# Causal attention of eight cores: four rounds of four heads become eight pieces of four heads by half of the queries, with TensorE's order in a table

**Trace summary.** One profiled execution on the slowest core, in us unless ns is written; L12 is line 12 of the kernel. 1 busy time (PEld: TensorE's weight loads), 2 busy tenths in 40 slices (PEclk: granted clock), 3 DMA queues, 4 the chain that ended last, 5 costly groups with the idle time before them and its releaser, 6 DMA issues. The chain is left out here.

```text
span 956.0 us, 14429 instructions; the slowest of 8 cores (948.6 to 956.2 us)
## 1 busy us (share of the span) xinstructions
PE 728.0 (76%) x5068; PEld 414.7 (43%) x5068; DVE 614.0 (64%) x1220; ACT 417.6 (44%) x825; POOL 412.4 (43%) x348
## 2 busy tenths in 40 slices
PE   4477777777879998868978898867556676878776
PEld 1011355554323332336766476643222333665465
DVE  4599554644798772177745575457899967646523
ACT  4532123322125656536653476336533413644552
POOL 3275302303002222259912786031797818904821
PEclk9589877977999999989989799989688879999888
DMA  6872000006620000011110011001455411100110
GB/s 175 234 184 69 11 1 23 11 1 136 154 78 8 1 2 2 1 64 24 36 24 11 1 36 35 13 17 46 162 191 170 139 52 23 35 13 12 23 24 12
DMA packets 18502, 53.85 MB, mean 56 GB/s; under 512 B 3983, under 2 KB 6415, under 8 KB 17263
## 3 DMA queue, kind: packets, MB, share of 16 engines
q1 hardware_dynamic: 18431, 52.93, 20.2%
HBM read 44.00 MB, written 1.64 MB: 48 GB/s over the span
## 5 line engine op out<-in xcount | busy, mean ns | idle before, releaser
L1692 DVE TENSOR_REDUCE causal_peak_parts<-psum 128x1 f32<-128x512 f32 (+3 forms) x152 | 91.6, 654 | 16.2 <-PE psum L1520 8.8
L2462 POOL TENSOR_TENSOR arena<-arena,w_minus_half 128x16 f32<-128x16 f32 x27 | 78.5, 2908 | 34.6 <-DVE arena L2315 34.6
L1643 ACT ACTIVATE arena<-psum 128x512 f32<-128x512 f32 (+1 forms) x152 | 74.4, 602 | 42.8 <-PE psum L1551 38.1
L1463 POOL TENSOR_SCALAR_AFFINE_SELECT arena<-arena 128x128 f32<-128x128 f32 (+2 forms) x88 | 30.0, 344 | 126.4 <-ACT arena L1643 123.2
L1010 POOL TENSOR_TENSOR arena<-arena 128x1024 f32<-128x1024 f32 (+1 forms) x33 | 74.9, 2287 | 21.1 <-POOLq L709 11.8
L2205 ACT ACTIVATE arena<-psum,arena 128x128 f32<-128x128 f32 x208 | 56.5, 384 | 56.5 <-DVE arena L2331 56.5
L1951 PE MATMUL psum<-weights_layers,arena 128*128 128x512 f32 x108 | 59.7, 680 | 16.2 <-DVE arena L2304 8.8
L1517 PE MATMUL psum<-arena 128*128 128x512 bf16 (+3 forms) x192 | 54.8, 329 | 8.3 <-DVE causal_peak_parts L1692 6.5
L1005 ACT ACTIVATE psum<-arena,weights_later 128x1024 f32<-128x1024 f32 x32 | 35.7, 1119 | 56.0 <-DVE arena L1046 56.0
L2457 POOL TENSOR_TENSOR arena<-arena 128x1024 f32<-128x1024 f32 x23 | 54.2, 2355 | 7.9 <-DVE arena L2304 7.9
L1551 PE MATMUL psum<-arena 128*128 128x512 bf16 (+3 forms) x192 | 51.1, 332 | 8.2 <-ACT arena L1643 5.8
(11 more groups left out here) (365 smaller groups left out, 1742.2 us busy)
## 6 DMA issues: line engine op xcount, KB each, us to landing
arena<-scan_rows_large SPq DMA_DIRECT2D x32, 512.0 KB, 4.4
arena<-scan_rows_small SPq DMA_DIRECT2D x32, 256.0 KB, 5.1
arena<-arena SPq DMA_DIRECT2D x54, 130.0 KB, 2.4
arena<-in_c_pads SPq DMA_DIRECT2D x4, 896.0 KB
arena<-causal_parts SPq DMA_DIRECT2D x18, 192.0 KB
weights_layers<-in_pack_layers SPq DMA_DIRECT2D x1, 3378.0 KB, 20.8
weights_later<-in_pack_later SPq DMA_DIRECT2D x1, 2094.5 KB, 11.2
causal_parts<-arena SPq DMA_DIRECT2D x6, 192.0 KB, 6.1
```

Of the source, the lines that this page charges most:

```text
L1643: act.activation(probs_of(r, kt)[:, heads[0]:heads[0] + len(heads), lo:hi], place, ACT.Exp, scale=SCALE).then_inc(probs.sem, 1)
L1692: dve.tensor_reduce(part[:, heads[0]:heads[0] + len(heads), qt, half:half + 1].rearrange("p h a -> p (h a)"), place[:, 0:len(heads) * size ...
L2462: pool.tensor_tensor(RN[:, s4, :], SS[:, s4, :], k.minus_half[:, 0:2 * HEADS], ALU.pow).then_inc(rn_in.sem, 1)
```

**Old kernel.**

| | us |
|---|---|
| median of three runs | 957.39 (957.18 to 960.71) |
| the profiled execution's own time | 958.07 |
| span of its slowest core | 956.2 |
| TensorE, VectorE, ScalarE, GpSimd busy | 728.0, 614.0, 417.6, 412.4 |
| clock granted to TensorE, mean of each core | 0.890 to 0.902 |

**Task.**

```python
def _L1_attn_a_ref(x, WQ, WK, WV, WO):
    NUM_HEADS = 16
    D_K = D_MODEL // NUM_HEADS
    ...
    mask = jnp.where(jnp.triu(jnp.ones((S, S), dtype=bool), k=1), -jnp.inf, 0.0).astype(x.dtype)
    ...
    Q, K, V = (heads(WQ), heads(WK), heads(WV))
    score = jnp.einsum('bhqd,bhkd->bhqk', Q, K) / jnp.sqrt(jnp.asarray(D_K, x.dtype))
    score = score + mask
    score = score - jnp.max(score, axis=-1, keepdims=True)
    score = jnp.exp(score)
    score = score / jnp.sum(score, axis=-1, keepdims=True)
    out = jnp.einsum('bhqk,bhkd->bhqd', score, V)
    out = out.transpose(0, 2, 1, 3).reshape(B, S, E)
    return out @ WO
...
x = x + _L1_attn_a_ref(_layernorm(x, axis=-1), L1_attn_a_WQ, L1_attn_a_WK, L1_attn_a_WV, L1_attn_a_WO)
```

**Modification.** The unit of work becomes a piece: four heads by one half (512) of the queries, eight pieces in all, the earlier half of a group before the later one. A piece of the earlier half has 11 score steps and 11 units of exponentials, one of the later half 27 and 27; there are 152 and 152 in all, as there were. The maxima's transpose, split and DMA are done for each piece, and so are the copy out of the result and its normalisation. A turn stands one score step behind the next piece's first, a "normal" of a piece three pieces later. TensorE's whole order is a string of 380 letters: p a pick, r a ring step (score, turn, normal, back, out), s a unit of exponentials, v the values of one key tile for one half. The picks of the later half of the queries stand in the string, among the first scores, and ScalarE alone empties them. The values keep their ones column beside them and are no longer copied for each round; a value matmul has 9 weight columns instead of 32, at the same four strips, and the two banks are cleared once. Q and K are stored in halves, so that there are 12 writes and 9 loads of a group where there were 6 and 6.

```diff
+CAUSAL_CHUNKS = ((0, (0,)), (0, (1,)), (1, (0,)), (1, (1,)), (2, (0,)), (2, (1,)), (3, (0,)), (3, (1,)))
+CAUSAL_LEAD, CAUSAL_BEHIND, CAUSAL_NORMAL, CAUSAL_OUTS = 1, 3, 7, 5
+CAUSAL_ORDER = (
+    "rrrprprprrrpprpprprrrrrrrrrrrssrrsssrrsrrvrrrsrrrsrssrrrrrsvrrrrrrvrrvrssrsrsrsrsvrsrsrssrvsrrssrsrssrrsrssrrv"
+    "rrvrssrsrrssrsrrsrvrsrrvrsrssrssrrsrrvsvvrssrrssrrsrrvrsvrssrvssrrsrvrssrrssrrssrsrsrssrsrrvsrrrvrsrsrrsssrrsv"
+    "rrsrvrrsssvsrsrsvrsrsvvrsrrrsssrrsrssrsrsvrvssrrvrssrvrsrsrssrsrrssrsrrssrsrvrsrrsrssrvrsrsrsrvrrssrvssrsvssvv"
+    "ssvssrssvsssvssvssrsvsssvsssvsssvssssssssvvvvrrrrr")
...
-    V = k.arena6[:, 0:TOK].rearrange("p (r j c) -> p r j c", r=ROUNDS, j=TPB)
-    VS = k.zpart(0).rearrange("p j (h e) -> p j h e", h=IN)
...
+    V = scratch[:, 2 * SEQ:2 * SEQ + TPB * HEADS * (HD + 1)].rearrange("p (j n e) -> p j n e", j=TPB, e=HD + 1)
...
-    kept = nc.dram_tensor("causal_parts", (2, GROUPS, PARTS, IN * HD, SEQ), BF16).ap()
+    kept = nc.dram_tensor("causal_parts", (2, GROUPS, HALVES, PARTS, HD * IN, BANK), BF16).ap()
...
+        def spot(hh, t):
+
+            return t // BANK * IN * BANK + hh * BANK + t % BANK
...
-            return PICKS[n][2] % 2 == 0
+            return n >= len(PICKS) // 2 or PICKS[n][2] % 2 == 0
...
-        scoring = [("score", i) for i in range(N1)]
-        LEAD = 12
-        SHORT = N1 + 1
-        soon = [("soon", i) for i in range(LEAD)]
-
-        NORMAL_AT = 16
-
-        def ring_steps(r):
-
-            steps = []
-            if r + 1 < ROUNDS:
-                ahead = soon if r + 2 < ROUNDS else []
-                steps = scoring[LEAD:] + ahead[0:2] + [("turn", 0)] + ahead[2:]
-            if r:
-                steps = steps[0:NORMAL_AT] + NORMAL + steps[NORMAL_AT:]
-            return steps
...
+        ring = []
+        for c in range(N):
+            body = [("score", c, i) for i in range(len(first_units[c]))]
+            if c:
+                body[CAUSAL_LEAD:CAUSAL_LEAD] = [("turn", c - 1, 0)]
+            if c >= CAUSAL_BEHIND:
+                body[CAUSAL_NORMAL:CAUSAL_NORMAL] = [("normal",) + x for x in outs[c - CAUSAL_BEHIND]]
+            ring += body
+        ring.append(("turn", N - 1, 0))
+        ring += [("normal",) + x for x in sum(outs[N - CAUSAL_BEHIND:], [])] + [(kind, 0, half) for kind in ("back", "out") for half in range(HALVES)]
+        at_ring = {step: n for n, step in enumerate(ring)}
...
+        def load_peaks(eng, c):
+
+            g, into = CHUNKS[c]
+            rows = IN * PER_HALF * len(into)
+            at = spot(0, into[0] * BANK)
+            eng.wait_ge(split.sem, split.at(4 * c + 4))
+            for a in range(PARTS):
+                place = QK[PEAK + a:PEAK + a + 1, g, 0, at:at + rows * P]
+                eng.dma_start(place.rearrange("a (p c) -> a p c", p=rows), lowb[0:rows, a, :]).then_inc(peaks_in[c % 2].sem, 16)
+
+        def wait_peaks(eng, c):
+            eng.wait_ge(peaks_in[c % 2].sem, peaks_in[c % 2].at(16 * PARTS * (c // 2 + 1)))
...
-                        sp.dma_start(kept[m, g].rearrange("a q t -> q a t"), parts[rows, m]).then_inc(written[g].sem, 16)
+                        for half in range(HALVES):
+                            some = parts[rows, m, :, half * BANK:(half + 1) * BANK]
+                            sp.dma_start(kept[m, g, half].rearrange("a q t -> q a t"), some).then_inc(written[g].sem, 16)
...
-                pool.memset(VS, 0.0).then_inc(ready.sem, 1)
-                pool.wait_ge(ready.sem, ready.at(2))
-                pool.memset(VS[:, :, :, HD:HD + 1], 1.0).then_inc(ready.sem, 1)
-                pool.memset(part[:, :, :, :], MASKED).then_inc(ready.sem, 1)
+                pool.memset(V[:, :, :, HD:HD + 1], 1.0).then_inc(ready.sem, 1)
+                pool.memset(OT, 0.0).then_inc(ready.sem, 1)
+                pool.memset(part[:, :, :, :, :], MASKED).then_inc(ready.sem, 1)
...
-                        mm = pe.matmul(bank[6 + half][STRIP * hh:STRIP * (hh + 1), lo - half * BANK:BANK], VS[:, kt, hh, :],
-                                       probs_of(r, kt)[:, hh, lo:hi], start=kt == 0, stop=(kt + 1) * P == hi)
...
+                        mm = pe.matmul(bank[6 + half][STRIP * hh:STRIP * hh + HD + 1, lo - half * BANK:hi - half * BANK], V[:, kt, IN * g + hh, :],
+                                       keeps[c, kt][:, hh, lo:hi], start=kt == 0, stop=(kt + 1) * P == hi)
...
+                early = len(PICKS) // HALVES
+                for n in range(early):
...
-                    more = min(2, ROUNDS - 1 - r)
-                    steps, start = ring_steps(r), ring_start(r)
-                    pe.wait_ge(peaks_in[r].sem, peaks_in[r].at(16 * PARTS))
-                    done, spent = 0, 0
-                    for kind, at, half, cost in items:
-                        spent += cost
-                        if kind == "second":
-                            second(at, r)
-                        goal = len(steps) * spent // whole if more > 1 else min(len(steps), len(steps) * spent * 3 // (2 * whole)) if more else len(steps) * max(0, spent - start_of_end) // (whole - start_of_end)
-                        while done < goal:
-                            if steps[done] == soon[0]:
-                                feed(r + 2)
-                            ring_step(steps[done], start + done, r)
-                            done += 1
-                        if kind == "values" and at < TPB - 2:
-                            values(at, half, r)
-                        elif kind == "values" and r:
-                            values(at, half, r - 1)
...
+                for kind in CAUSAL_ORDER:
+                    if kind == "p":
+                        pick(late)
+                        late += 1
+                    elif kind == "r":
+                        ring_step(rings)
+                        rings += 1
+                    elif kind == "s":
+                        exponents(scored, *seconds[scored])
+                        scored += 1
+                    else:
+                        values(*weighed[summed])
+                        summed += 1
...
+                act.copy(k.psum[:, 6 * BANK:8 * BANK], OT).then_inc(blank.sem, 1)
+                act.activation(OP[0:1, 0:1], OT[0:1, 0:1], ACT.Exp)
+
+                def outputs(c):
+
+                    act.wait_ge(pv.sem, pv.at(before(ends, c + 1)))
+                    for half in CHUNKS[c][1]:
+                        old = [n for n in range(c) if half in CHUNKS[n][1]]
+                        if old:
+                            act.wait_ge(s1_free.sem, s1_free.at(at_ring["normal", old[-1], half] + 1))
+                        act.copy(OT[:, half * BANK:(half + 1) * BANK], bank[6 + half]).then_inc(o_in.sem, 1)
...
-                        act.activation(probs_of(r, kt)[:, heads[0]:heads[0] + len(heads), lo:hi], place, ACT.Exp, scale=SCALE).then_inc(probs.sem, 1)
-                        if i == 3 and r:
-                            outputs(r - 1)
-                outputs(ROUNDS - 1)
+                        act.activation(keeps[c, kt][:, heads[0]:heads[0] + len(heads), lo:hi], place, ACT.Exp, scale=SCALE).then_inc(probs.sem, 1)
+                        if i == CAUSAL_OUTS and c:
+                            outputs(c - 1)
+                outputs(N - 1)
```

More of the change, by code:

```diff
@@ L1262, in causal_attention @@
     GROUP = IN * SEQ
+    CHUNKS = CAUSAL_CHUNKS
+    N = len(CHUNKS)
     QK = k.big[:, 0:SLOTS * GROUP].bitcast(BF16).rearrange("p (s m t) -> p s m t", s=SLOTS, m=2)
@@ L1296, in causal_attention @@
     loaded = [k.count(f"causal_loaded{s}") for s in range(SLOTS)]
-    peaks_in = [k.count(f"causal_peaks_in{s}") for s in range(SLOTS)]
+    peaks_in = [k.count(f"causal_peaks_in{s}") for s in range(2)]
     with ExitStack() as mem:
@@ L1305, in causal_attention @@
         OP = REST6[:, 3 * P:3 * P + SEQ]
-        part = sb("peak_parts", [P, IN, TPB, 2])
-        top = sb("top", [P, IN, TPB])
+        part = sb("peak_parts", [P, HALVES, IN, PER_HALF, 2])
+        top = sb("top", [P, HALVES, IN, PER_HALF])
         inv = sb("inverses", [P, HALVES, PER_HALF, IN])
@@ L1336, in picked_place @@
             c, m, h = PICKS[n]
-            return QK[0:ROWS, 0, m, h * SEQ + c * BANK:h * SEQ + (c + 1) * BANK]
+            return QK[0:ROWS, 0, m, spot(h, c * BANK):spot(h, c * BANK) + BANK]
         CLEARED = SLOTS + 1
-        CREDITS = ((s1_free, RING), (probs, RING), (pv, 2), (o_in, 1))
+        CREDITS = ((s1_free, RING), (probs, RING))
         for s, v in CREDITS:
             s.passed(v)
[L1343 to L1357, removed]
@@ L1378, in causal_attention @@
[L1378 to L1406, removed]
@@ L1407, in causal_attention, with first_of, second_of @@
-        whole = sum(x[3] for x in items)
-        start_of_end = sum(x[3] for x in items[0:14])
+        def first_of(tiles):
+            units = []
+            for qt in tiles:
+                for half, (_, n) in enumerate(halves((qt + 1) * P, BANK)):
```

(155 more changed lines are left out.)

90 lines of the change are left out of this document (37 added, 53 removed).

**Effect.** Change in run time: -1.4%.

| | before | after |
|---|---|---|
| median, 20 runs each | 958.69 us (955.48 to 1008.86) | 951.43 us (941.17 to 988.34) |
| ratio of the runs that the comparison keeps | | 0.9859, 95% interval 0.9835 to 0.9884 |

In the profiled execution cores 2, 3, 6 and 7 were granted a TensorE clock of 0.81 in this stage; I therefore read core 0 (span 938.9 us, mean clock 0.899), and means over cores 0, 1, 4 and 5, which ran at full clock in the middle and the tail. The first two fences are the busy time of core 0 by stretch (columns as in the earlier trace rows), before and then after.

The account below looks back on a forecast made before the run. VectorE was taken to bound the start and the last turn, TensorE the middle. Last turn near 361 instead of 365 us, then near 24 instead of 38: stage 18 to 28 us earlier, 24 taken, 933 us, range 920 to 947.

Parts of the forecast that it names:

- Behind the last turn about 24 us instead of 38, and the same 5 us of end: After the last turn: 34 exponentials left instead of about 52, mixed with 15 value steps, near 24 us instead of 38.
- VectorE sets the last turn: Up to the last turn: VectorE's work, about 108 us from 242, sets it near 361 us instead of 365.
- The 119 us: Stretch from 242 us to the last turn: VectorE's about 108 us of work at nine tenths in use.
- Scores begin 7 us earlier, exponentials some 20: Stage start: eight picks move among the scores, 11 maxima instead of 38 precede a turn; starts some 7 and 20 us earlier.
- 18 to 28: Whole stage: claimed to end some 18 to 28 us earlier, of which 24 us was taken off the time.
- The other side: Value matmuls with 9 columns no longer run side by side: 155 us, time near 1,085 us; slower in all 0.05.
- the rival that was called milder: TensorE's fixed order makes engines wait on each other: time near 955 us; slower in all 0.05.

**Why the prediction was right in direction and too large in its gain.**

The time was forecast at 933 us, 24 us off, range 920 to 947. It came to 943.9 us (957.39 x the ratio 0.9859), 13.5 us off.

**Main cause of what was measured.** Less is left to do once the last maxima are known: 34 units of exponentials instead of about 52, mixed with values. From the last turn to the stage's end it takes 27.1 us instead of 42.5, and the stage ends 13.7 us earlier on the cores at full clock. Two parts of the change are needed for it. The mixed order, in which TensorE works on older pieces while new maxima are on their way, is worth most: with four whole groups and such an order the kernel keeps 8.9 of the 13.5 us, the small parts of the change included, and has 35.0 us behind the last turn. The pieces make the rest behind the last turn shorter still, 27.1 us, but take 7 us more from the first maximum to the last turn (119.8 against 112.8). With the same pieces, and the scores spread in proportion with nothing held back for the time of the maxima's transfer, there are 30.2 us behind the last turn, but the turn comes 57 us later, and the kernel is 5.4% slower than before (1006.77 us). Not run alone were the pieces with the whole of the old rule, and the small parts: the later picks among the scores, the values with 9 columns, and ScalarE's table load (1.3 us), which stood right ahead of the first exponential and is now made while ScalarE waits.

**"Behind the last turn about 24 us instead of 38, and the same 5 us of end": right.** 29 us were forecast, 27.1 measured; 43 stood for before, 42.5 measured.

**"VectorE sets the last turn": wrong, and this is the step that failed.** The forecast added up VectorE's work, about 108 us from 242 us on, and took it as nine tenths in use: 119 us. With the maxima taken over half of the keys only, 15.6 us less VectorE work between the fourth and the last turn (52.1 to 36.5), that stretch stayed at 57.2 us against 57.5. TensorE is busy 57.47 of 57.50 us there; with the 64 mask matmuls of that stretch left out, 3.5 us, it took 55.4. So TensorE's work limits that stretch, for 2.1 us of those 3.5. It had 118 instead of about 100 units of exponentials to fit in ahead of the last turn, and the forecast named its work (104 us; TensorE was busy for about 111 us on one core) as a remark instead of as the limit. In the stretch before it, from the first maximum to the fourth turn, neither engine's work was the limit (63.7 us with VectorE's cut, 63.5 with TensorE's, 62.3 with neither), but transfers (below). A VectorE that looked 90% busy was only following.

**The 119 us: luck.** From the first maximum to the last turn it took 119.8 us, as forecast, but for other reasons: the waits for transfers in the first half, TensorE's work in the second. With the loads issued later the same stretch takes 112.2 us, with VectorE's work unchanged.

**"Scores begin 7 us earlier, exponentials some 20": half right.** The scores began 2.7 us earlier (245.9 instead of 248.6 us), as TensorE stood 1.5 to 5.5 us for the mask and the pads, 3.5 MB that are loaded in front of the mask. The first exponentials began at 265.5 instead of 280.5 us on one core, 15 us earlier, as TensorE stood another 4.05 us there for the maxima of the first piece (3.0 to 4.4 on all cores).

**What held up the first stretch: the loads.** On one core the maxima of the first piece were sent from 257.0 us on and had landed only at 264.7. The loads of the third group, issued from 254.1 us on, ran beside them, and the fourth group's, from 263.7 to 272 us, went ahead of the second piece's maxima (279.8 us); nobody needs either before the fifth piece's scores. The kernel before issued the fourth group's loads only behind its first maxima (275.4 and 273.5 us). With the loads of the third group issued behind the second piece's maxima and those of the fourth behind the fourth piece's, TensorE's two waits for the first two pieces' maxima fell from 7.6 to 0.7 us on that core, the first stretch (first maximum to fourth turn) from 62.3 to 54.7 us, and the kernel gained 6.7 us more (ratio 0.9789). The forecast had no term for transfers. With an earlier start as well (mask and pads sooner, scores 2.6 us earlier) nothing more was gained, as the wait for the first maxima came back with 2.2 to 3.0 us.

**The sum.** Its own terms made 18 us (4 for the last turn, 14 behind it); 24 was taken, from the upper half of "18 to 28". Measured: the last turn 1.7 us later instead of 4 earlier, the rest behind it 15.4 us shorter. So the terms alone missed by 4 to 5 us, and the other 6 us of the miss are the step from 18 to 24. The missing 5.7 us at the last turn are of the size of what later loads gave back, 6.7 us in the kernel and 7.5 at the last turn.

**The other side.** Value matmuls of 9 columns instead of 32 run side by side as before: 384 of them, 490 ns each, cover 39.2 us (41.6 before). The fear was void. (Its 155 us are what would be added: 384 x 0.511 = 196 us one after the other, less the 41.6 that they cover.) An order that makes the engines wait on each other is the rival that was called milder, near 955 us, and is dearer than that: the proportional order on eight pieces, with nothing held back, took 1006.77 us.

**What to carry to other kernels.**

Splitting work finer pays here only with an order that keeps older work in hand for each round trip; the two belong to one change, and finer pieces without that cover cost far more than the whole gain. Four whole groups with a good order kept two thirds of it. When two engines both look 90 to 100% busy, halve the cost of one before calling it the limit. When a critical small transfer starts earlier than it used to, look at what else is in flight then: prefetches that were harmless before must be moved behind it.

**What the runs showed of the hardware.**

A transfer of 4 KB took 2.0 us to land as a rule (median of 24) and 6.4 us at most, in the stretch in which the loads ran, though it was issued from ScalarE's queue and the loads from SyncE's (core 0, lines of the tile that holds the maxima, up to 262 us; then all 24):

```profile
L1425 ACTq DMA_DIRECT2D arena<-causal_low_parts x3: 600/604/775, 257.0 to 258.3; - x3
DMA to landing us min/median/max: 2.5/4.0/6.4
...
DMA to landing us min/median/max: 1.7/2.0/6.4
```

With the later loads the first piece's three landed in at most 2.7 us, and the third piece's, now issued at 281 us just behind the third group's loads, in up to 7.0 us, for which no TensorE wait shows: the delay moves with the loads, and what counts is who waits (core 0, first and third piece):

```profile
DMA to landing us min/median/max: 2.3/2.3/2.7
...
DMA to landing us min/median/max: 2.2/2.3/7.0
```

The Trainium skill, "DMA: Bandwidth & Descriptors", section "Issuing engines are not separate DMA queues", says that transfers started by different engines run on the same DMA engines and interleave. The trace agrees: the 6.4 us of a transfer from ScalarE's queue fell to 2.7 when only SyncE's loads were moved.

The clock made the waits dearer than their length. After the 5.49 us in which core 5 waited ahead of its first score, TensorE was granted 0.50 of its clock (1.2 instead of 2.4 GHz) until 250 us, and 1.00 from 252 us on (columns as in the earlier trace rows). A 128-column matmul shows 0.31 us in the first, and 0.22 us from about 252 us on:

```profile
247.30:250.00 2.70, 2.66 (x18) 2.20 (x19) 1.54 (x3) 0.00 (x0) 0.00 (x0) 0.50 0.37 111
252.00:256.00 4.00, 4.00 (x25) 2.16 (x24) 2.87 (x5) 2.54 (x5) 0.00 (x0) 1.00 0.68 154
```

```profile
247.40 0.31 PE L1518 MATMUL psum<-causal_mask,w_identb 128*128 128x128 bf16 x1
247.50 0.31 PE L1516 MATMUL psum<-arena 128*128 128x128 bf16 x1
247.61 0.31 PE L1518 MATMUL psum<-causal_mask,w_identb 128*128 128x128 bf16 x1
...
251.93 0.22 PE L1518 MATMUL psum<-causal_mask,w_identb 128*128 128x128 bf16 x1
```

The granted clock of core 0's first stretch says the same: 0.89 with the waits for the maxima, 0.97 with the later loads.
